# The passage from an attention stage to a stage of cumulated sums: weight parts by target, and the last row tiles' outputs spread over later tiles

### What does this kernel compute?

```python
# 1: cross attention; _qdq is a symmetric int8 rounding of each row
out = _qdq(o) @ _qdq(wp).T + bp                # o: softmax(q k^T) v, 16 heads
x = x + out
# 2: cumulated sums, on _layernorm(x)
qkv = _rms(x) @ w_qkv.T
q, k, v = jnp.split(qkv, 3, axis=-1)
q, k = _rms(q), _rms(k)
w = jnp.exp(k)
kv_cum = jnp.cumsum(w * v, axis=1)
w_cum = jnp.cumsum(w, axis=1)
y = jax.nn.sigmoid(q) * (kv_cum / (w_cum + 1e-06))
u, g = jnp.split(y @ w_swiglu.T, 2, axis=-1)
x = x + u * silu(g) @ w_out.T
# 3: a spline chosen for each row by sign patterns
```

### Which lines change?

The split of the projection weights into high and low parts goes by target (three instructions of 2048 elements a row on each of ScalarE and VectorE) in place of by input chunk (four of 1536). The first target's high part is made two attention steps earlier, and the two others after the first rows have been turned. In the last attention step `turn(0)` and the transposes of tile 6's codes come directly behind the transposes of the attention weights, and on VectorE the low part of the turned tile comes ahead of tile 6's output and of the low parts of targets 1 and 2. Tile 6's scaling and residual move into tile 0 of the second stage. Tile 7's output is dealt out: scale in tile 1, first two rounding steps on ScalarE and three on VectorE in tile 2, codes in tile 3, transposed copy in tile 4, projection, residual, statistics in tile 5. The root of the row variance is taken for tiles 6 and 7 apart (in tiles 1 and 5) and no longer together (in tile 3). Declarations are left out below.

```diff
@@ -176,7 +176,7 @@
         dve.link(nc.vector.bn_stats(stat[:, t], x_sb[:, t]))
         dve.link(nc.vector.bn_aggr(mv[:, t], stat[:, t]))
-    EARLY, LATE = slice(0, T - 2), slice(T - 2, T)
+    EARLY, SIXTH, SEVENTH = slice(0, T - 2), slice(T - 2, T - 1), slice(T - 1, T)
     pw = scope()
     raw = sb(pw, "raw", [P, KC * 3 * D])
     parts = sb(pw, "parts", [P, 2 * KC * 3 * D], F32R)
...
@@ -647,6 +650,10 @@
                 if 2 <= u <= U:
                     turn_weights(u - 2)
                     turn_weights(u - 1)
+                if u == U:
+                    turn(0)
+                    pe.wait_ge(s_wpt, T - 2)
+                    turn_outputs(T - 2, ps_m)
                 if u >= 4:
                     weigh_values(u - 3)
                 if 2 <= u <= U:
@@ -684,16 +691,10 @@
                 else:
                     pe.wait_ge(s_tpc, KC + n)
                 turn_weight(KC + n, m_bf)
-            if u == U:
-                pe.wait_ge(s_exp, 2 * U - 2)
-                turn(0)
-            if 1 <= t < T and step == 7:
+            if 1 <= t < T - 1 and step == 7:
                 if t == 1:
                     pe.wait_ge(s_tpc, 2 * KC)
-                if t + 1 < T:
-                    pe.wait_ge(s_qt, t + 2)
-                else:
-                    pe.wait_ge(s_wpt, t - 1)
+                pe.wait_ge(s_qt, t + 2)
                 turn_outputs(t - 1, ps_m)
             if t >= 2 and step == 0:
                 project_outputs(t - 2, ps_m)
@@ -814,9 +815,6 @@
             nc.scalar.activation(pT[:, (u - 1) % 3].rearrange("p c n -> p (c n)"), turned_bank(u - 1),
                                  ACT.Copy).then_inc(s_ptc, 1)
-        def weights_high(c):
-            nc.scalar.activation(qw_h[:, c], qw_raw[:, c], ACT.Copy).then_inc(s_qwh, 1)
-
         def near_output_weight(o):
             act.wait_ge(s_wsc, 2)
             if o >= 2:
@@ -842,6 +840,10 @@
             if u != U - 2:
                 exponentials(u)
             if u == LAST + 1:
+                act.wait_ge(s_qw, 16)
+                act.wait_ge(s_kt, U)
+                act.wait_ge(s_vps, 2 * B)
+                weights_high(0)
                 exponentials(u + 1)
             if u == 1:
                 act.wait_ge(s_bc, 1)
@@ -865,17 +867,9 @@
             if u == U - 7:
                 norm_estimates(EARLY)
             if u == U - 1:
-                act.wait_ge(s_qw, 16)
-                act.wait_ge(s_kt, U)
-                act.wait_ge(s_vps, 2 * B)
-                weights_high(0)
-                weights_high(1)
                 norm(0)
         turned_weights(U - 1)
         turned_weights(U)
-        weights_high(2)
-        weights_high(3)
-        norm(1)
     def attention_vector(v):
         def query(t):
@@ -1030,9 +1024,12 @@
             steps = outputs_steps()
             if step == 4 and t + 1 < T:
                 query(t + 1)
+            if u == U:
+                turned_low(0)
+                v.tensor_copy(tri_r[:], tri[:]).then_inc(s_tri, 1)
             if t >= 2 and step == 0:
                 outputs_turned(t - 2, ps_m)
-            if t >= 2 and step == 1:
+            if t >= 2 and step == 1 and t < T:
                 outputs_projected(t - 2, ps_m)
                 residual(t - 2)
                 v.wait_ge(s_x1, t - 1)
@@ -1081,12 +1078,13 @@
                     dve.mark(ins)
                 v.wait_ge(dve.sem, dve.n)
                 v.engine_nop().then_inc(s_on, 1)
-            if t >= 1 and step == 2:
+            if 1 <= t < T and step == 2:
                 outputs_biased()
-            if u in (U - 1, U):
-                for c in range(2 * (u - U + 1), 2 * (u - U + 1) + 2):
-                    v.wait_ge(s_qwh, c + 1)
-                    v.tensor_tensor(qw_l[:, c], qw_raw[:, c], f32(qw_h[:, c]), ALU.subtract).then_inc(s_qwl, 1)
+            if u == U - 1:
+                weights_low(0)
+            if u == U + 2:
+                weights_low(1)
+                weights_low(2)
             if u == U - 7:
                 norm_args(EARLY, RMS_EPS)
             if u == U - 6:
...
@@ -1262,13 +1259,25 @@
         if t >= 1:
             nc.tensor.wait_ge(s_ylo, t)
         else:
-            nc.tensor.wait_ge(s_wpt, T)
+            nc.tensor.wait_ge(s_wpt, T - 1)
         for c in range(KC):
             ins = nc.tensor.transpose(ps_y[:, c * P:(c + 1) * P], y_sb[:, t % 2, c * P:(c + 1) * P], ident[:])
         ins.then_inc(s_yps, 1)
+    def weights_high(n):
+        nc.scalar.activation(qw_h[:, :, n], qw_raw[:, :, n], ACT.Copy).then_inc(s_qwh, 1)
+
+    def weights_low(n):
+        nc.vector.wait_ge(s_qwh, n + 1)
+        nc.vector.tensor_tensor(qw_l[:, :, n], qw_raw[:, :, n], f32(qw_h[:, :, n]), ALU.subtract).then_inc(s_qwl, 1)
+
+    def near_outputs():
+        nc.scalar.wait_ge(s_oscale, 1)
+        act_c.link(nc.scalar.activation(near, o_b, ACT.Identity, bias=magic[:, 0:1], scale=o_inv[:]))
+        nc.scalar.activation(near, near, ACT.Identity, bias=magic[:, 1:2]).then_inc(s_onear, 1)
+
     def norm(t):
-        nc.scalar.wait_ge(s_root, 2 if t >= LATE.start else 1)
+        nc.scalar.wait_ge(s_root, 1 + max(0, t - SIXTH.start + 1))
         if t >= 2:
             nc.scalar.wait_ge(s_t, t - 1)
         nc.scalar.activation(hn[:, t % 2], x_sb[:, t], ACT.Identity, bias=nshift[:, 1, t:t + 1],
@@ -1278,12 +1287,16 @@
         nc.tensor.wait_ge(s_hn, t + 1)
         if t >= 1:
             nc.tensor.wait_ge(s_tlo, t)
+        if t == 5:
+            nc.tensor.wait_ge(s_oqT, T)
+        elif t == 6:
+            nc.tensor.wait_ge(s_wpt, T)
         for c in range(KC):
             ins = nc.tensor.transpose(ps_t[:, c * P:(c + 1) * P], hn[:, t % 2, c * P:(c + 1) * P], ident[:])
         ins.then_inc(s_t, 1)
     def cumulation_sync(sp):
-        sp.wait_ge(s_qwl, KC)
+        sp.wait_ge(s_qwl, 3)
         for n in range(NR):
             sp.dma_start(f_raw[:, n], a["wffn"][n]).then_inc(s_f[n], 16)
@@ -1295,48 +1308,64 @@
                                ALU.mult, ALU.add).then_inc(s_xh, 1)
         chunk_low(0)
+    def turned_low(t):
+        nc.vector.wait_ge(s_thi, t + 1)
+        nc.vector.tensor_tensor(hT_l[:, t % 2].rearrange("p c n -> p (c n)"), ps_t[:],
+                                f32(hT_h[:, t % 2]).rearrange("p c n -> p (c n)"), ALU.subtract).then_inc(s_tlo, 1)
+
     def cumulation_vector(v):
-        def turned(t):
-            v.wait_ge(s_thi, t + 1)
-            v.tensor_tensor(hT_l[:, t % 2].rearrange("p c n -> p (c n)"), ps_t[:],
-                            f32(hT_h[:, t % 2]).rearrange("p c n -> p (c n)"), ALU.subtract).then_inc(s_tlo, 1)
-
-        v.tensor_copy(tri_r[:], tri[:]).then_inc(s_tri, 1)
-        turned(0)
-        outputs_scale(T - 1)
+        steps = outputs_steps()
         for t in range(T):
+            if t == 4:
+                outputs_turned(T - 1, ps_t)
+            if t == 5:
+                outputs_projected(T - 1, ps_t)
+                residual(T - 1)
+                v.wait_ge(s_x1, T)
+                row_stats(T - 1)
+                norm_args(SEVENTH, RMS_EPS)
             if t >= 1:
                 weighted(t - 1)
+            if t == 1:
+                v.wait_ge(s_x1, T - 1)
+                row_stats(T - 2)
+                norm_args(SIXTH, RMS_EPS)
             if t >= 3:
                 y_low(t - 3)
             if t >= 2:
                 mixed(t - 2)
+            if t == 1:
+                norm_roots(SIXTH)
+            if t == 5:
+                norm_roots(SEVENTH)
             if t == 3:
-                norm_roots(LATE)
-            if t == 0:
-                for go in outputs_steps():
-                    go()
+                steps[5]()
                 outputs_codes(T - 1)
-            if t == 2:
-                outputs_turned(T - 1, ps_y)
             v.wait_ge(s_sq, 2 * t + 2)
             dve.link(v.tensor_scalar(mse[:, t], ms[:, t], 1.0 / D, RMS_EPS, ALU.mult, ALU.add))
             v.engine_nop().then_inc(s_ln, 1)
             if t + 1 < T:
-                turned(t + 1)
+                turned_low(t + 1)
             root_vector(rq[:, t], mse[:, t], rq0[:, t], rq1[:, t])
             dve.link(v.tensor_scalar(nrq[:, t:t + 1], rq[:, t, 1:2], -1.0, None, ALU.mult))
             v.engine_nop().then_inc(s_rk, 1)
             if t >= 1:
                 denominator(t - 1)
+            if t == 0:
+                outputs_projected(T - 2, ps_m)
+                residual(T - 2)
+                outputs_biased()
+            if t == 1:
+                outputs_scale(T - 1)
+                v.wait_ge(dve.sem, dve.n)
+                v.engine_nop().then_inc(s_oscale, 1)
             if t == 2:
-                outputs_projected(T - 1, ps_y)
-                residual(T - 1)
-                v.wait_ge(s_x1, T)
-                row_stats(T - 1)
-                norm_args(LATE, RMS_EPS)
+                v.wait_ge(s_onear, 1)
+                steps[2]()
+                steps[3]()
+                steps[4]()
```

(31 more changed lines are left out.)

### Where does the old version spend its time?

How to read it: one execution, slowest core, us unless ns; L and a number is a source line. 1 busy time by engine, 2 the same in 40 slices (tenths; PEclk the granted TensorE clock), 3 DMA queues, 4 the chain that set the end, 5 groups by cost and what they waited for, 6 DMA issues and landing times.

```text
span 776.1 us, 12198 instructions
## 1 busy us (share of the span) xinstructions
PE 692.0 (89%) x4618; PEld 561.9 (72%) x4618; DVE 502.0 (65%) x873; ACT 370.1 (48%) x828; POOL 316.8 (41%) x224
## 2 busy tenths in 40 slices
PE   0479999999999999996899998999999999999860
PEld 0468887888888888885677776888888788888640
DVE  6977878555555564458677785344433698666688
ACT  4366766666666666657355564222222323222244
POOL 5542797656565652101000034534434254435000
PEclk9989998999999999998899999999999999999955
DMA  9020000400000000000300023232232223210002
GB/s 347 27 109 28 30 29 27 191 28 29 28 29 28 29 29 2 1 2 7 157 0 1 1 70 126 87 117 82 85 119 82 82 81 117 88 41 1 1 0 109
DMA packets 11226, 47.46 MB, mean 61 GB/s; under 512 B 1888, under 2 KB 2208, under 8 KB 10656
## 3 DMA queue, kind: packets, MB, share of 16 engines
q1 hardware_dynamic: 11168, 46.68, 17.2%
HBM read 44.58 MB, written 2.10 MB: 60 GB/s over the span
## 4 chain that ended last, share of the span: by engine, by line
PE 73%; DVE 14%; ACT 9%; issue 3%; POOL 1%; DMA 0%; ACTq 0%; DVEq 0%
PE ps_qkv L149 10%; PE ps_qkv L150 10%; PE ps_qkv L151 10%; PE ps_kv L149 4%; PE ps_kv L150 4%; PE ps_kv L151 4%; PE ps_o L637 4%; PE ps_s L585 3%; PE ps_pt L149 3%; PE ps_pt L150 2%; PE ps_pt L151 2%; PE ps_kv L622 2%; PE ps_pt L622 2%; ACT q_f L726 2%; ACT qd L736 1%
## 5 line engine op out<-in xcount | busy, mean ns | idle before, releaser
L1196 POOL TENSOR_TENSOR parts<-raw,parts 128x1536 fp32r<-128x1536 f32 (+1 forms) x38 | 116.7, 3077 | 164.8 <-ACT parts L1190 164.8
L149 PE MATMUL ps_qkv<-yT_h,parts 128*128 128x512 f32 x256 | 101.7, 397 | 3.7 <-POOL parts L1196 3.4
L151 PE MATMUL ps_qkv<-yT_h,parts 128*128 128x512 f32 x256 | 101.3, 396 | 0.0
L150 PE MATMUL ps_qkv<-yT_l,parts 128*128 128x512 f32 x256 | 101.3, 396 | 0.0
L1658 ACT ACTIVATE xf<-ps_qkv 128x512 f32<-128x512 f32 x32 | 19.1, 596 | 148.8 <-PE ps_qkv L151 148.8
L149 PE MATMUL ps_kv<-parts 128*128 128x256 f32 (+1 forms) x256 | 89.8, 351 | 0.0
L150 PE MATMUL ps_kv<-parts 128*128 128x256 f32 (+1 forms) x256 | 87.4, 341 | 0.0
L151 PE MATMUL ps_kv<-parts 128*128 128x256 f32 (+1 forms) x256 | 87.0, 340 | 0.0
L1712 DVE TENSOR_TENSOR z<-ps_qkv,xf 128x512 f32<-128x512 f32 x32 | 22.1, 692 | 98.1 <-PE ps_qkv L151 95.6
L994 DVE TENSOR_REDUCE nmax<-ps_s 128x4 f32<-128x1024 f32 x31 | 38.0, 1224 | 62.1 <-PE ps_s L585 61.6
L476 POOL TENSOR_TENSOR parts<-c_raw,parts 128x1024 fp32r<-128x1024 f32 x16 | 38.6, 2413 | 88.7 <-ACT parts L709 88.5
(11 more groups left out here) (382 smaller groups left out, 1708.6 us busy)
## 6 DMA issues: line engine op xcount, KB each, us to landing
raw<-in_wffn SPq DMA_DIRECT2D x32, 768.0 KB, 4.3
c_raw<-in_ctxT SPq DMA_DIRECT2D x16, 512.0 KB, 3.4
raw<-in_wqkvT SPq DMA_DIRECT2D x1, 3072.0 KB, 11.8
raw<-in_wkvT SPq DMA_DIRECT2D x4, 512.0 KB, 8.2
out<-raw SPq DMA_DIRECT2D x8, 256.0 KB, 2.1
x_sb<-in_x SPq DMA_DIRECT2D x1, 1536.0 KB, 12.2
raw<-in_wq SPq DMA_DIRECT2D x1, 1024.0 KB, 6.5
raw<-in_wp SPq DMA_DIRECT2D x1, 1024.0 KB, 4.7
```

The costliest lines, as they stand in the source:

```text
L149: nc.tensor.matmul(out_ap, ll, rh, start=start, stop=False)
L150: nc.tensor.matmul(out_ap, lh, rl, start=False, stop=False)
L151: return nc.tensor.matmul(out_ap, lh, rh, start=False, stop=stop)
L1196: ins = nc.gpsimd.tensor_tensor(f_l[:, n % NR, w], f_raw[:, n % NR, w], f32(f_h[:, n % NR, w]), ALU.subtract)
```

### How long did it take before?

| | |
|---|---|
| median of three | 778.25 us (774.81 to 778.7) |
| the profiled execution | 777.9 us, its span 776.1 us |
| TensorE matmuls busy | 692.0 us (89%) |
| VectorE busy | 502.0 us (65%) |
| ScalarE busy | 370.1 us (48%) |
| GpSimd busy | 316.8 us (41%) |
| chain that ended last | TensorE 73%, VectorE 14%, ScalarE 9%, issue 3%, GpSimd 1% |
| TensorE busy, 364 to 372 us | 1.94 of 8.00 us, mean granted clock 0.71 |
| TensorE busy, 372 to 376 us | 4.00 of 4.00 us, mean granted clock 0.54 |
| TensorE busy, 400 to 420 us | 17.82 of 20.00 us, granted clock 1.00 |
| TensorE busy, 420 to 450 us | 29.98 of 30.00 us, granted clock 1.00 |

### What was expected?

The prediction saw TensorE waiting on VectorE at the border, a second-stage loop without slack, and feed-forward bound by TensorE. It summed 778.25 - 6.9 (border) + 5.7 (dealt work) = 777.0 us, range 771.5 to 781.5 us.

### What happened to the run time?

Faster: a run takes 0.77% less time than it did.

| | before | after |
|---|---|---|
| median, this comparison | 775.97 us (7 runs, 774.81 to 778.7) | 770.6 us (7 runs, 767.46 to 772.68) |
| ratio | | 0.9923, 95% interval 0.9905 to 0.9942 |
| the profiled execution, its span | 777.9 us, 776.1 us | 772.68 us, 770.9 us |

What follows compares the result with a forecast made beforehand.

Steps and rivals of the forecast that it cites:

- Feed-forward, bound by TensorE, passes the difference on: Feed-forward stage: TensorE bounds it, so the net difference from the border and the second stage reaches the end unchanged.
- The early start at the border: Border from attention to the first projection: projection at 365 to 366 us instead of 371.97, bringing 6 to 7 us.
- The 6.06 us of idleness: TensorE idle from 365.91 to 371.97 us, ended by VectorE's low part of the turned tile; the change was to shorten it.
- the second target's low part: VectorE's weight split at the border: ready at 368.6 us, just keeping up with the projections.
- The second stage: Loop over tiles after the border: dealt VectorE work costs about 9 us against 3 before; 6 us given back, 5.7 in the sum.
- the loop of one tile has no slack: Second stage: VectorE work between the turned tile and a tile's last VectorE step moves TensorE almost one for one.
- Tile 1 (the scale of tile 7's output): Second stage, dealt VectorE work in tile 1: the scale costs 1.4 us net.
- Tile 2 (three rounding steps): Second stage, dealt VectorE work in tile 2: three rounding steps cost 2.2 us.
- The copy in tile 4: Second stage, dealt VectorE work in tile 4: the copy costs 0.4 us.
- The output in tile 5: Second stage, tile 5: the whole output costs 3.2 us, with a short wait for its matmuls.
- The norm of tile 7: Second stage, behind the output in tile 5: waits on ScalarE for the roots and delays the squares, 1.9 us.
- The one packet of tile 7's output in the kernel before: Second stage before the change: four VectorE instructions of about 0.7 us and small ones, from 403.07 us, cost about 3 us.

### Why was the prediction wrong?

**The main cause of the measured outcome** is where four tiles stand in memory, which the prediction didn't look at. The diff declares `magic`, 8 bytes a partition, in a scope that stays open in place of one that is closed. That put the operands of the feed-forward matmuls (`hid_h`, `hid_l`, `yT_h`, `yT_l`) on multiples of 64 bytes, 32 bytes past one before. Their 1,152 matmuls then start 0.2270 instead of 0.2333 us apart on average, 7 us over the stage. With this alone, 32 unused bytes in the kernel before, the kernel took 770.42 against 776.29 us (ratio 0.9933); with the tiles put back in the kernel after it took 776.63 us (ratio 1.0007). The whole change measured 0.9923.

**The step that failed: "Feed-forward, bound by TensorE, passes the difference on".** The stage was taken to have the same length in both kernels. It had 269.5 us before and 262.5 us after, at the same granted clock, with the same instructions and TensorE busy in nearly all of it. A stage that TensorE fills isn't thereby of fixed length: the time of each matmul can change with a declaration elsewhere.

**The early start at the border was expected to bring 6.9 us; it brought 8.8 us.** The 6.06 us of idleness went, as forecast. But the first projection starts 8.28 us earlier, as TensorE's part of attention ends 2.2 us earlier too (16.24 us from the common point before, 14.02 us after), and the prediction took that end as fixed. Part of the 2.2 us is the clock: the four bf16 matmuls of tile 6's projection took 1.04 us in place of 1.91 us, and the mean granted clock was 0.79 from 362 to 365 us in the kernel after and 0.65 from 364 to 366 us in the kernel before. How large a part wasn't measured. The prediction had also left the clock at the first projections out of its sum. Before, after the idleness, the first nine projection matmuls ran at the lower of the two levels, 0.43 us apart; now TensorE works up to them and they run at the higher one, 2.4 GHz, which gives about 9 x 0.2 = 1.8 us. Of that 0.7 us goes to a wait for the second target's low part, which the prediction took to keep up; some 0.5 us more is lost up to the first sums and wasn't traced. With the first turned tile put back behind the splits the kernel took 778.97 us, 8.4 us more than after: the start at the border is worth its full length.

**The second stage was expected to give back 5.7 us; it gave back 9.4 us** (first to last sums 75.26 us before, 84.66 us after). The prediction's own terms add up to 9.1 us against 3, so 6.1 us and not the 5.7 us of its sum. The mechanism was right: the loop of one tile has no slack, and TensorE's waits for the VectorE step that frees the sums grew from 1.8 to 9.8 us. With tile 7's output work on VectorE and ScalarE left out the kernel took 760.44 us, 8.6 us less by the ratios, and the waits were 3.1 us. The sizes were off, measured by the distance from one tile's sums to the next against that of the kernel before (9.89 us for the first, 10.34 us for the others):

- Tile 1 (the scale of tile 7's output), predicted 1.4 us, measured 3.8 us. The scale is one instruction of 0.68 us and seven small ones that hang on one another, 2.1 us in the timeline, and the distance grew by 2.6 us with it; the statistics and the root of tile 6, which the prediction left out there, are 1.25 us (11.14 us remain without tile 7's output).
- Tile 2 (three rounding steps), predicted 2.2 us, measured 3.7 us. The three steps took 2.3 us on VectorE (400.78 to 403.11 us), about as priced; the rest came ahead of them, as VectorE's low part of the next turned tile started 3.6 us after the sums and, one tile later, 2.3 us after them. In the execution profiled, the granted clock was at the lower level behind the wait of 3.42 us, and the sums ran 0.43 us apart. With the tiles moved back, as long a wait stood there and the lower level came only behind the sums, from 392.1 us on; the same distance was 13.37 us. So some 0.6 us hangs on whether the slow stretch meets the sums, and 0.7 us stays open.
- The copy in tile 4, predicted 0.4 us: that distance, in which the codes of tile 3 fall too, grew by 0.3 us, of which 0.2 us stays without tile 7's output. The output in tile 5, predicted 3.2 us, measured 3.2 us. The norm of tile 7, predicted 1.9 us, measured 1.4 us.
- The one packet of tile 7's output in the kernel before (13.49 us for that tile) was put at about 3 us and measured 3.15 us.

The timeline of TensorE in the kernel after shows the wait ahead of the second tile's sums and the slow matmuls behind it:

```profile
394.19 0.80 PE L1254 MATMUL ps_w<-hid_l,tri_r 128*128 128x512 f32 x1 [3.42 <-DVE z L1214]
394.79 0.63 PE L1255 MATMUL ps_w<-hid_h,tri_r 128*128 128x512 f32 x1
395.21 0.63 PE L1254 MATMUL ps_wv<-hid_l,tri_r 128*128 128x512 f32 x1
```

Both terms were too small, by 1.9 and 3.7 us: -8.8 + 9.4 = +0.6 us, where -6.9 + 5.7 = -1.2 us was forecast. For the order of work alone a forecast of nearly no difference came out (ratio 1.0007), which is in part luck, since the two errors cancel.

The forecast for the kernel did not come out: 770.6 us lies below the range that began at 771.5 us. Of the 6.4 us to the predicted 777.0 us, 2.3 us are the base, as the prediction started from 778.25 us, the median of three runs, and seven runs gave 775.97 us. From 778.25 us the measured ratio would give 772.3 us, just inside the range. The rest is the placement, 7 us that the forecast didn't have, less the 1.8 us by which the order of work did worse than forecast; these three make 7.5 us, and the 1.1 us between the sum and the 6.4 us is not taken apart.

### What carries over to other kernels?

When a diff moves, adds or drops a tile, list the addresses of all tiles behind it and compare the start-to-start distance of matmuls in stages that the diff doesn't touch, before any theory of the schedule. The size of the moved tile says little: here 8 bytes shifted the operands by 32, and 512 bytes left them where they were. A padding of 32 bytes is a cheap experiment, and it keeps a gain of the placement from being booked to a new order. Work dealt over a loop without slack costs its full length wherever it lands, small dependent instructions included; dealing pays only if each piece falls into a wait that is there.

### What did the runs show of the hardware?

- fp32 matmuls (tiles of type fp32r) of 512 columns, each with a weight load of 128, at granted clock 1.00: 0.2268 to 0.2270 us apart on average in a feed-forward stage with both operands on multiples of 64 bytes, 0.2330 to 0.2334 us with one or both 32 bytes past. Seen at three places of `hid_h` (184096 and 184160 slow, 184128 fast) and three of `hT_h` (137984 and 138560 fast, 138528 slow). Other offsets, types and widths weren't run, and what in the chip does it stays open.
- Within the fast places there are two levels. With the stationary operand on a multiple of 128 bytes (`hT_h` at 137984) the distances settle at 228.8 ns, with it 64 bytes past one (138560) at 226.7 ns; the moving operand, 62016, was 64 past one in both. The last two groups of six down matmuls, which read `hid_h2` and `hid_l2`, show it within the feed-forward stage: with `hid_h2` at 137984, in the kernel before with 32 unused bytes, they are 228.9 ns apart, and with it at 138528, in the kernel after, 233.8 ns, though `hid_h` and `yT_h` stand at the same places in both.
- Behind matmuls with an operand off the multiple, some seven distances are uneven before they settle. With only `yT_h` and `yT_l` displaced, the first seven distances of each twelve down matmuls had a mean of 232 ns and the last five of 227 ns.
- The Trainium skill, TensorE: Matmul & The Clock Gate, section Back-to-back issue gap, says that in a stream of weight loads and matmuls both set the spacing, about 131 ns at N = 512, and gives N / 2.4 + 2.5, about 216 ns, for an isolated warm matmul. No run here comes down to either: the shortest mean of a settled stretch is 226.7 ns, and the measurement decides.
- The Trainium skill, SBUF — State Buffer, section Specifications (TRN2), names cache lines of 16 bytes. All places here are multiples of 16, and the spacing still differs by 3% between them.
- The projections of the second stage on multiples of 64 bytes were 0.2284 to 0.2293 us apart on average, not 0.2270 us as in the feed-forward stage. The lower figure holds the uneven start of each short stretch, behind which they settle at 226.7 ns; the higher one has the multiple of 128 besides.
- Behind a wait of 3.42 us TensorE's sums ran at the lower level of the clock in one profiled execution of the new order. Behind one of 3.44 us in another, with the tiles moved back, they ran at the higher level, and the projections after them at the lower one (14.01 and 13.37 us for the same tile distance). So part of the price of a wait is the clock behind it.
